# Half of the gate multiply of three tiles in four goes from VectorE to GpSimd, by way of a ScalarE copy

**Profile.** How to read it: one execution, slowest core, us unless ns; L and a number is a source line. 1 busy time by engine, 2 the same in 40 slices (tenths; PEclk the granted TensorE clock), 3 DMA queues, 4 the chain that set the end, 5 groups by cost and what they waited for, 6 DMA issues and landing times. The chain is left out here.

```text
span 1618.7 us, 53235 instructions
## 1 busy us (share of the span) xinstructions
PE 1502.7 (93%) x20960; PEld 1325.7 (82%) x20960; DVE 1556.8 (96%) x5996; ACT 1088.4 (67%) x2964; POOL 417.2 (26%) x359
## 2 busy tenths in 40 slices
PE   2999999999999999999999999999999998989997
PEld 1788888988888888888788888788887887878887
DVE  5999999999999999999999999999999999999994
ACT  5567867766876678676758766686777755555641
POOL 3011223323222421243213324212422142211001
PEclk8999999999999999999999999999999999999999
DMA  5111101111101111011110111101111001111011
GB/s 182 28 28 28 28 4 27 29 28 28 28 2 28 28 35 28 2 35 28 34 28 4 33 28 34 28 5 32 28 34 34 22 15 34 34 35 34 12 29 37
DMA packets 26154, 48.51 MB, mean 30 GB/s; under 512 B 4528, under 2 KB 5680, under 8 KB 25776
## 3 DMA queue, kind: packets, MB, share of 16 engines
q1 hardware_dynamic: 25904, 45.11, 10.7%
HBM read 7.34 MB, written 4.19 MB: 7 GB/s over the span
## 5 line engine op out<-in xcount | busy, mean ns | idle before, releaser
L522 PE MATMUL acc<-upw,sg 128*128 128x128 f32 x4096 | 484.6, 277 | 0.0
L522 PEld LDWEIGHTS acc<-upw,sg 128*128 128x128 f32 x4096 | 470.0, 192 | 2.6
L604 ACT ACTIVATE sg<-stream 128x512 f32<-128x512 f32 x512 | 305.9, 598 | 171.5 <-PE stream L489 147.0
L487 PE MATMUL stream<-xs,down 128*128 128x128 f16 x2048 | 353.6, 220 | 36.7 <-ACT flipped L751 15.5
L488 PE MATMUL stream<-xs,down 128*128 128x128 f16 x2048 | 353.2, 220 | 0.0
L489 PE MATMUL stream<-xs,down 128*128 128x128 f16 x2048 | 353.1, 220 | 0.0
L1138 DVE TENSOR_TENSOR sg<-sg,gate 128x1024 f32<-128x1024 f32 x256 | 304.8, 1206 | 26.1 <-PE gate L511 26.1
L511 PEld LDWEIGHTS gate<-vbd,hot_b 128*128 128x128 f16 x8192 | 258.8, 99 | 63.0 <-DMA vbd<-vw 43.9
L511 PE MATMUL gate<-vbd,hot_b 128*128 128x64 f16 x8192 | 270.0, 194 | 37.0 <-DMA vbd<-vw 27.1
L1128 DVE TENSOR_TENSOR hot_b<-iota_b,b 128x4096 f16<-128x4096 f16 x128 | 301.2, 2373 | 0.0
L487 PEld LDWEIGHTS stream<-xs,down 128*128 128x128 f16 x2048 | 201.7, 98 | 56.8 <-ACT flipped L751 22.3
(11 more groups left out here) (141 smaller groups left out, 2626.6 us busy)
## 6 DMA issues: line engine op xcount, KB each, us to landing
vbd<-vw SPq DMA_DIRECT2D x128, 192.0 KB, 3.6
vbd<-vw SPq DMA_DIRECT2D x128, 64.0 KB, 2.0
out<-x_all SPq DMA_DIRECT2D x16, 256.0 KB, 2.1
x_all<-x SPq DMA_DIRECT2D x1, 3584.0 KB, 12.6
sg<-down_t SPq DMA_DIRECT2D x1, 1024.0 KB, 6.7
x_all<-x SPq DMA_DIRECT2D x1, 512.0 KB, 3.5
sg<-w_gu_t SPq DMA_DIRECT2D x1, 256.0 KB, 4.3
w_qkv<-w_qkv_t SPq DMA_DIRECT2D x1, 192.0 KB, 3.8
```

Of the source, the lines that this page charges most:

```text
L487: pe.matmul(o, down[:, 0, e], xs[:, odd, 0, tok], start=True, stop=False)
L522: pe.matmul(acc[:, t, :], sg[:, t % 2, a, :], upw[:, a, :], start=(a == 0), stop=False)
L604: act.activation(sg[:, t % 2, 4 * j:4 * j + 4, :].rearrange("p a t -> p (a t)"), bank(f"down {t}", m, j), ACT.Silu).then_inc(dn_out, 1)
```

**Timings so far.**

| what | value |
|---|---|
| time, median of 3 (lowest to highest) | 1619.04 us (1618.84 to 1619.55) |
| the profiled execution's own time; its span | 1620.48 us; 1618.7 us |
| busy PE | 1502.7 us (93%) |
| busy DVE | 1556.8 us (96%) |
| busy ACT | 1088.4 us (67%) |
| busy POOL | 417.2 us (26%) |
| mean granted TensorE clock | 0.989 of full |
| one ScalarE copy PSUM to SBUF, 128x512 (`sim`) | 599 ns |

**Reference program.**

```python
def ffn(h):                                   # h = layernorm(x)
    q = (h @ w_queries.T).reshape(b, t, 2, heads, n)
    sim = einsum('btphn,hkpn->pbthk', q, keys)            # 128 keys, 4 heads
    sx, ix = top_k(sim[0], 8); sy, iy = top_k(sim[1], 8)
    scores, pos = top_k(all sums sx + sy, 8)
    indices = the pairs ix * 128 + iy at pos              # of 2048 experts
    ew = silu(einsum('btd,bthkd->bthk', h, down_embed[indices])) * softmax(scores)
    experts = einsum('bthk,bthkd->btd', ew, up_embed[indices])
    return (silu(h @ w_gate.T) * (h @ w_up.T)) @ w_down.T + experts

x = x + 0.5 * ffn(layernorm(x))
x = x + mixer(layernorm(x))       # q, k, v; cumulative sums of exp(k) and exp(k) * v
x = x + 0.5 * ffn(layernorm(x))
```

**Change tried.** For tiles 1, 2 and 3 of each slot, the multiply of the second half (h = 1) is no longer done by VectorE. ScalarE copies that half of `gate` from PSUM into SBUF (`lend_gate`, into `act_u`, whose earlier content is used up by then), and GpSimd multiplies `sg` by the copy (`weigh_lent`). The next tile's `gates` waits for the ScalarE copy in place of the multiply, and `experts_up` waits for both multiplies. In GpSimd's order `qk_scales` and the odd blocks' `divisors` stand later, and the third lent multiply stands ahead of `low_part`.

```diff
--- before.py
+++ after.py
@@ -175,6 +175,8 @@
         hot_d = sem("hot_d")
         g_mm = sem("g_mm")
         sg_d = sem("sg_d")
+        gate_out = sem("gate_out")
+        half_d = sem("half_d")
         up_mm = sem("up_mm")
         acc_out = sem("acc_out")
         res_d = sem("res_d")
@@ -255,6 +257,23 @@
 
             return [m // 2 for m in mixed(n, 2) if m % 2]
 
+        LENT = (1, 2, 3)
+        KEPT = [(t, h) for t in range(TPB) for h in range(2) if not (h and t in LENT)]
+
+        def weighed(n, t, h):
+
+            return len(KEPT) * n + KEPT.index((t, h)) + 1
+
+        def lent(n, t):
+
+            return len(LENT) * n + LENT.index(t) + 1
+
+        def permuted(h):
+            return gate[:, h].rearrange("p c f -> p (c f)").rearrange("p (g q a) -> p a q g", q=Q, a=NA)
+
+        def half_of(t, h):
+            return sg[:, t % 2].rearrange("p a (q g) -> p a q g", q=Q)[:, :, :, h * GR // 2:(h + 1) * GR // 2]
+
         def schedule(body):
 
             for n in range(-2, SLOTS):
@@ -362,6 +381,7 @@
             "p (r c) -> p r c", c=K // 4)
         picked = pair[:].rearrange("p m c -> p (m c)")[:, 0:2 * TPB * H * K].rearrange("p (s m k) -> p s m k", s=2, k=K)
         tail = x_t
+        lent_gate = act_u[:].rearrange("p c t -> p (c t)").rearrange("p (a q g) -> p a q g", a=NA, q=Q)
         bclamp = bits[:].rearrange("p r c -> p (r c)").bitcast(F32)
 
         @block.sync
@@ -503,7 +523,11 @@
                     pe.wait_ge(vbd_in if t else vbd0_in, 64 * (n + 1))
                 pe.wait_ge(hot_d, 4 * n + t + 1)
                 for h in range(2):
-                    wait(pe, sg_d, 8 * n + 2 * t + h - 1)
+                    owner, u = (n, t - 1) if t else (n - 1, TPB - 1)
+                    if owner >= 0 and (u, h) in KEPT:
+                        pe.wait_ge(sg_d, weighed(owner, u, h))
+                    elif owner >= 0:
+                        pe.wait_ge(gate_out, lent(owner, u))
                     for i in range(16):
                         g = 16 * h + i
                         o = gate[:, h, i // 8, (i % 8) * 64:(i % 8 + 1) * 64]
@@ -517,7 +541,9 @@
                 if t == 0:
                     wait(pe, acc_out, n)
                 tok = slice(t * P, (t + 1) * P)
-                pe.wait_ge(sg_d, 8 * n + 2 * t + 2)
+                pe.wait_ge(sg_d, weighed(n, t, 0 if t in LENT else 1))
+                if t in LENT:
+                    pe.wait_ge(half_d, lent(n, t))
                 for a in range(NA):
                     pe.matmul(acc[:, t, :], sg[:, t % 2, a, :], upw[:, a, :], start=(a == 0), stop=False)
                 if t == 0:
@@ -607,6 +633,7 @@
             def take_mlp(m, odd):
                 wait(act, up_mm, 4 * (m - 1))
                 wait(act, mlp_d, m)
+                wait(act, half_d, len(LENT) * m)
                 for j in range(4):
                     act.wait_ge(mlp_mm, 4 * m + j + 1)
                     o = bank("mlp", m, j)
@@ -614,6 +641,13 @@
                         act.activation(act_g[:, odd, j, :], o, ACT.Silu).then_inc(mlp_out, 1)
                     else:
                         act.copy(act_u[:, j - 2, :], o).then_inc(mlp_out, 1)
+
+            def lend_gate(n, t):
+
+                act.wait_ge(g_mm, 8 * n + 2 * t + 2)
+                act.wait_ge(mlp_d, n + 1)
+                wait(act, half_d, lent(n, t) - 1)
+                act.copy(lent_gate, permuted(1)).then_inc(gate_out, 1)
 
             def store_twice(m, odd):
                 act.wait_ge(tail_d, at(m, "a_t"))
@@ -771,6 +805,8 @@
                     take_down(n, 1)
                 for m in mixed(n, 4):
                     take_gate(m)
+                if cur:
+                    lend_gate(n, 1)
                 if second and n > -2:
                     rows_there(n + 2)
                 if nxt:
@@ -782,6 +818,8 @@
                     take_down(n, 2)
                 for m in mixed(n, 0):
                     mix_statistics(m)
+                if cur:
+                    lend_gate(n, 2)
                 if second and n > -2:
                     normalise(n + 2)
 
@@ -791,6 +829,8 @@
                     take_turned(n + 2, odd)
                 for m in mixed(n, 0):
                     mix_rows(m)
+                if cur:
+                    lend_gate(n, 3)
 
                 if nxt:
                     act.wait_ge(tail_d, at(n + 1, "shifted"))
@@ -916,6 +956,12 @@
                 pool.tensor_tensor(wkv[:, buf, 1], wkv[:, buf, 1], offset[:, 1, None, :].broadcast_to(shape),
                                    ALU.add).then_inc(share_d, 1)
 
+            def weigh_lent(n, t):
+
+                pool.wait_ge(gate_out, lent(n, t))
+                pool.wait_ge(dn_out, 16 * n + 4 * t + 4)
+                pool.tensor_tensor(half_of(t, 1), half_of(t, 1), lent_gate, ALU.mult).then_inc(half_d, 1)
+
             def residual(n):
                 pool.wait_ge(acc_out, n + 1)
                 xv = x_all[:, rows_of(order[n][1]), :]
@@ -938,17 +984,21 @@
                         divisors(m)
                 if cur:
                     pool.wait_ge(hot_d, 4 * n + 3)
+                    weigh_lent(n, 1)
                 if second and n > -2:
                     deviation(n + 2)
+                if cur:
+                    pool.wait_ge(hot_d, 4 * n + 4)
+                    weigh_lent(n, 2)
+                for m in mixed(n, 0):
+                    mix_scales(m)
+                for m in mixed(n, 1):
+                    qk_scales(m)
                 for m in mixed(n, 3):
                     if m % 2:
                         divisors(m)
-                for m in mixed(n, 1):
-                    qk_scales(m)
-                if cur:
-                    pool.wait_ge(hot_d, 4 * n + 4)
-                for m in mixed(n, 0):
-                    mix_scales(m)
+                if cur:
+                    weigh_lent(n, 3)
                 if second and n > -2:
                     if nxt:
                         pool.wait_ge(tail_d, at(n + 1, "shifted"))
@@ -1133,9 +1183,7 @@
 
                 dve.wait_ge(dn_out, 16 * n + 4 * t + 4)
                 dve.wait_ge(g_mm, 8 * n + 2 * t + h + 1)
-                s = sg[:, t % 2].rearrange("p a (q g) -> p a q g", q=Q)[:, :, :, h * GR // 2:(h + 1) * GR // 2]
-                g = gate[:, h].rearrange("p c f -> p (c f)").rearrange("p (g q a) -> p a q g", q=Q, a=NA)
-                dve.tensor_tensor(s, s, g, ALU.mult).then_inc(sg_d, 1)
+                dve.tensor_tensor(half_of(t, h), half_of(t, h), permuted(h), ALU.mult).then_inc(sg_d, 1)
 
             def invert(m):
                 share = wkv[:, m % 4, 0]
@@ -1203,7 +1251,6 @@
                     weigh(n, 1, 0)
                     if nxt:
                         best_there(n + 1, 2)
-                    weigh(n, 1, 1)
                 elif nxt:
                     wait_apart(dve, top_d, 64 * (n + 1) + 32 + 2 * H)
                 if nxt:
@@ -1229,9 +1276,7 @@
                     for h in range(H):
                         where_y(n + 1, 3, h)
                     pairs_there(n + 1)
-                if cur:
-                    weigh(n, 2, 1)
-                elif nxt:
+                if nxt and not cur:
                     wait_apart(dve, tail_d, at(n + 1, "pairs_b"))
 
 
@@ -1246,8 +1291,6 @@
                     mix_residual(m)
                 if nxt:
                     pick_second(n + 1)
-                if cur:
-                    weigh(n, 3, 1)
                 for m in mixed(n, 3):
                     invert(m)
                 if second:
```

**Estimate beforehand.** VectorE was taken as the bound, then TensorE, capping the gain at about 84 us; after losses at low_part, the picks and ScalarE, about 1.0 us a slot was kept: 1619 - 32 = 1587 us, range 1555 to 1615 us.

**Effect.** New time over old: 1.0296, so slower.

The change makes the kernel slower: 1669.75 us (median; 1664.83 to 1670.84) against 1619.30 us in the same comparison, a ratio of 1.0296 with a 95% interval of 1.0272 to 1.0321. The profiled execution took 1664.83 us; its span is 1662.8 us against 1618.7 us.

A forecast was written before the change was run, and what follows sets the result against it.

The forecast's parts named there:

- VectorE bounds the kernel, and three multiplies a slot, some 116 us, leave it: VectorE, busy 50.15 of 51 us a slot, loses three of eight 1206 ns gate multiplies: 3.6 us a slot, 116 us.
- GpSimd needs about 2.37 us for each, ScalarE about 1.2 us for a copy: Added per slot: about 7 us on GpSimd beside 15.22 us busy, 3.6 us on ScalarE beside 37.84 us.
- Meeting VectorE's 16-bit picks costs about half a microsecond a slot: Third lent multiply beside VectorE's picks: one_hot took 2.79 against 2.24 us, so about half a microsecond a slot returns.
- The third lent multiply is the one that meets VectorE: Of the three lent multiplies, the forecast named only the third as meeting VectorE's 16-bit picks, about half a microsecond a slot.
- low_part comes late and TensorE stands 1 to 2 us in slots with mixer work: Copy wait and 2.4 us multiply ahead of low_part use up 2.9 us of slack; TensorE stands 1 to 2 us.
- ScalarE's copies hold its later bank reads only a little, and TensorE's 84 us of idle time are the ceiling: Copies delay ScalarE's bank reads a little; TensorE's 2.6 us idle a slot over 32 slots caps the gain, about 84 us.
- Strongest way to the other side: ScalarE holds the stream banks and stalls TensorE, about 1635 us: ScalarE waits in order for gates and GpSimd, stalling TensorE over 3 us a slot; chance of slower overall 0.12.

**Why the prediction was wrong.**

The main cause: while GpSimd worked on the lent multiplies, and on `low_part` (which makes what TensorE's next score matmuls need) that the third of them pushes back, VectorE's instructions with two inputs in SBUF stood still, and so did a copy and a TENSOR_SCALAR of one input each; together they lost more than VectorE was spared. The change took 111.9 us of multiplies from VectorE, and nine groups of its other instructions grew by 121.9 us: about 60 us beside the third lent multiply, 27 us beside the second, 26 us beside `low_part` and 9 us beside other GpSimd work. With each lent multiply replaced by a GpSimd instruction of the same length (2455 ns against 2410 ns) that reads 13 instead of 1024 elements a partition (and leaves those halves without their gates), ScalarE's copies and all waits kept, the kernel took 1612.0 us instead of 1669.75 us, and VectorE's busy time fell from 1568.5 to 1455.5 us. That is still 25 us above the forecast of 1587 us, and that part lies in waits, named below.

Point by point:

- *VectorE bounds the kernel, and three multiplies a slot, some 116 us, leave it.* Right: 111.9 us left by the rows.
- *GpSimd needs about 2.37 us for each, ScalarE about 1.2 us for a copy.* Right for GpSimd (2410 ns); a copy took 1008 ns.
- *Meeting VectorE's 16-bit picks costs about half a microsecond a slot.* This is the step that failed. Beside the third lent multiply alone it came to about 60 us over 32 slots, 1.9 us a slot; with the second one, `low_part` and the rest to 121.9 us, 3.8 us a slot, seven times as much. The half microsecond was read from a place where `one_hot` took 2.79 us instead of 2.24 us. There an earlier GpSimd instruction was already running:

```profile
857.08 1.28 POOL L915 TENSOR_TENSOR wkv<-wkv,q_exp 128x512 f32<-128x512 f32 x1
```

  It ended at 858.36 us, and `one_hot`, which began at 857.72 us, lost 0.55 us of the 0.64 us that were left of it. The row gave the rest of one short instruction, not the price of a meeting. What is lost is nearly all that is left of GpSimd's instruction when VectorE's begins, up to 2 us for a lent multiply: `pair` (the sums of candidate scores), 0.42 us alone, took 2.38 us when it began 0.26 us after one. In the other order it is GpSimd that waits: the 3.33 us that one of its instructions took in the same place, 1.27 us elsewhere, were two microseconds behind `one_hot`.
- *The third lent multiply is the one that meets VectorE.* Incomplete: the second met `pair` in 28 of the 32 slots (415 to 1262 ns in the mean of all), float32 work of two SBUF inputs. The meeting isn't a matter of 16 bits: no MAX8 or FIND_INDEX8 of the changed kernel took more than 0.34 us (0.31 us in the kernel before), and the gate multiplies with an input in PSUM that began inside a lent one took 1.22 us, while `pair` and the copy of `pos` (the positions of the best sums) did not keep their times. The Trainium skill, page "SBUF — State Buffer", section "Who interferes with whom", says that a VectorE instruction with two SBUF inputs contends with a GpSimd instruction that reads SBUF, that copies and tensor_scalar can contend in a two-port mode, and that one of at most one SBUF input outside those modes does not. The trace agrees: `pair` 1262 ns instead of 415 ns, the copy of `pos` 754 ns instead of 294 ns, `bits` (a tensor_scalar) 1204 ns instead of 227 ns, the gate multiply 1214 ns instead of 1206 ns.
- *low_part comes late and TensorE stands 1 to 2 us in slots with mixer work.* Right in itself: 22 waits and 41.2 us, against 5.0 us. Its price in time was larger than that, since the late low_part also stood in the way of VectorE's picks: put ahead of the third lent multiply, it brought the kernel from 1669.75 to 1641.4 us, with 27.6 us less of VectorE's busy time. That busy time was then 15.9 us below the kernel before's, and the kernel was still 22 us slower, so waits have a part in the loss too.
- *ScalarE's copies hold its later bank reads only a little, and TensorE's 84 us of idle time are the ceiling.* Too hopeful. With the short-reading instruction in place of each lent multiply the kernel gained only 7.6 us on the 1619.66 us beside it: VectorE was idle for 153.5 us, and waited 55.4 us for ScalarE's `sim` (2.8 us in the kernel before) and 53.0 us for TensorE's gates (26.1 us); with low_part early as well it took 1606.9 us. The mean busy share of ScalarE, 67%, had hidden that in a slot with mixer work it is full for some 18 us, where the third copy lies. How much of these waits the copies make was not isolated.
- *Strongest way to the other side: ScalarE holds the stream banks and stalls TensorE, about 1635 us.* Not what made the change slower: with all of ScalarE's copies and their waits kept, and only the lent multiplies replaced, the kernel took 1612.0 us.

The three lent multiplies aren't alike. With tile 1 alone lent, beside MAX8, FIND_INDEX8 and a multiply from PSUM, the kernel took 1590.4 us, a ratio of 0.9815 (0.9798 to 0.9831) to the kernel before, and kept 34.7 of 35.6 us. With tile 3 alone lent, beside the picks, it took 1674.1 us, a ratio of 1.0341, and VectorE's busy time rose by 27.3 us though 38.4 us had left. The change that was timed mixes one piece that pays with one that costs. The cost of tile 3 is not that of the multiply alone: of some 67 us that VectorE's other instructions lost there, about 29 us stood beside the multiply and 25 us beside low_part, which was still behind it.

Beside the stretch the idle time of VectorE grew by 32.4 us. How much of this follows from the stretch, how much from the late low_part and how much from the copies is not split. TensorE's mean granted clock fell as well, from 0.989 to 0.972: where TensorE was busy 0.82 of 4 us, the next 4 us show 0.50, the 1.2 GHz level. The fall came with the stretch: with the lent multiplies replaced, and with tile 1 alone lent, the clock was 0.989 again. What it cost was not isolated.

**What to carry to other kernels.**

Before work goes from VectorE to GpSimd, list what VectorE runs in the time of the lent piece, and price a meeting with the whole rest of GpSimd's instruction and not with a share of it: here a 0.42 us instruction took 2.38 us. Give GpSimd's SBUF work to stretches in which VectorE runs MAX8, FIND_INDEX8 or a multiply with one input in PSUM, which kept their times here, and try one piece at a time, since the one that stood in such a stretch gained 29 us and the one beside the picks, with low_part pushed behind it, lost 54 us. On an engine that runs in order, look at the stretch where the new instruction will stand and not only at its mean busy share; here that is argued from the order and not isolated.

**What the runs showed of the hardware.**

- A stretched VectorE instruction waits whole rather than running slower. In the nine groups 95 instructions were stretched by over 0.1 us; GpSimd's had begun first in each, and after its end VectorE's took its own undisturbed time less 0.13 to 0.15 us: it ended 0.08 us later for `bits` (0.23 us alone), 0.28 us for `pair` (0.42 us) and 0.55 us for a `pick` of 1024 elements (0.68 us).
- GpSimd's power of 128x13, 2455 ns long, does not hold up `pair`, though it reads from SBUF too: the 30 that began inside one took 0.41 to 0.43 us. Its row in the timeline, and the `pair` that began 0.16 us after it:

```profile
864.10 2.42 POOL L964 TENSOR_TENSOR spare<-ones 128x13 f32<-128x13 f32 x1 [1.29 <-issue]
```

```profile
864.26 0.42 DVE L1050 TENSOR_TENSOR pair<-cand_x,top_y 128x256 f32<-128x256 f32 x1
```

The Trainium skill, page "SBUF — State Buffer", section "SBUF: two separate sides", has the shared pair held for the whole instruction by whichever engine starts first. The multiply's rows agree; for the power the measurement decides, and it leaves VectorE free for nearly all of its 2.4 us.
- A copy of one SBUF input (`pos`, uint16) is held up as an instruction of two inputs is: 2.12 us beside a lent multiply where it takes 0.29 us alone.
